# A fused LSTM, Mamba, attention and FFN block on eight cores: new orders in the norm and QKV stage and a moved C copy in the scan

## What was changed

- In the scan ScalarE's C copy of a row stands behind that row's second decay instead of ahead of it, and behind the work of the next chunk's front at the row's first tile. `bc_rest` uses the tile of `rstd`, and the mean is taken by a matmul with ones and a scale of 1/D in the logarithm.
- The K and V bias is loaded during Mamba, with the QKV weights; the Q bias and the float16 identity lie in the tile of w3, whose load is issued last in the block, behind the last pair and the last value.
- GpSimd selects the own quarter of `vT` by scalars (four products, three sums) instead of TensorE; it also scales all values, of which VectorE did four.
- ScalarE takes the first transposes after one square, loads no table by hand at the start of the block, and copies no own quarter; the second group's norm comes ahead of VectorE's first takes; the last two transposes come after three projections instead of four; the projection of the own quarter stands behind the first pair.

```diff
@@ -1130,13 +1129,13 @@
                 for r in range(ROWS):
                     j, n = r // DS, r % DS
                     for c in range(CI):
-                        if c == 0 and r:
-                            c_row(r)
                         if c >= (1 if r else 2):
                             decay(r, c)
                         if c == CI - 1 and r + 1 < ROWS:
                             decay(r + 1, 0)
                             b_row(r + 1)
+                        if c == 1 and r:
+                            c_row(r)
                         if j + 1 < NCH:
                             front(j + 1, n * CI + c)
                         z(j, n * CI + c)
@@ in mamba, smaller edits @@
-        rest = s.sb("bc_rest", [P, L])
+        rest = rstd
-        mean = s.sb("mean_m", [P, P])
-                            last = nc.tensor.matmul(ps_f[:, :], mean[:, :], sq[:, k, :], start=k == 0, stop=k == KD - 1)
+                            last = nc.tensor.matmul(ps_f[:, :], one[:, :], sq[:, k, :], start=k == 0, stop=k == KD - 1)
-                        nc.scalar.activation(rstd[:, :], ps_f[:, :], ACT.Ln, bias=1e-6).then_inc(S["ln"], 1)
+                        nc.scalar.activation(rstd[:, :], ps_f[:, :], ACT.Ln, scale=1.0 / D, bias=1e-6).then_inc(S["ln"], 1)
                         dve.wait_ge(S["bc"], j + 1)
+                        dve.wait_ge(S["xn"], (j + 1) * KD)
...
@@ -1723,10 +1727,13 @@
             @block.sync
             def _(sp):
                 sems.clear_last(sp)
-                sp.dma_start(bias[:, :], A["b_qkv"].broadcast_to([P, 3 * D])).then_inc(S["bias"], 16)
+                sp.dma_start(b_q, A["b_qkv"][:, 0:D].broadcast_to([P, D])).then_inc(S["bias"], 16)
                 sp.dma_start(ident16[:, :], A["ident16"]).then_inc(S["ident"], 16)
                 for dst, src, landed in late:
                     sp.dma_start(dst, src).then_inc(landed, 16)
+                sp.wait_ge(S["t"], TK)
+                sp.wait_ge(S["v_pool"], NT)
+                sp.dma_start(*last_in[0:2]).then_inc(last_in[2], 16)
 
             @block.gpsimd
             def _(pool):
@@ -1736,21 +1743,32 @@
                     nc.gpsimd.memset(vs[:, tiles, :, HD + 1:], 0.0).then_inc(S["pad"], 1)
 
                 pads(slice(0, G))
-                for length in lengths:
-                    pool.wait_ge(length.S["ready"], 1)
-                select_own(pool, nc, sel, lambda q: r[:, q * OT:(q + 1) * OT].unsqueeze(2), rq[:, :, :], rq_tmp[:, :, :], S["own_r"])
+                link = chain(pool, S["own_in"])
+                for q in range(PARTS):
+                    pool.wait_ge(S["turned"], q + 1)
+                    link(nc.gpsimd.tensor_scalar(own_part[:, :, :] if q else vTq[:, :, :], vT[:, :, q * OWN:(q + 1) * OWN],
+                                                 sel[:, q:q + 1], None, ALU.mult))
+                    if q:
+                        link(nc.gpsimd.tensor_tensor(vTq[:, :, :], vTq[:, :, :], own_part[:, :, :], ALU.add))
                 pool.wait_ge(S["alpha"], 1)
                 for i in range(G):
                     xi, n = vector(i)
                     nc.gpsimd.tensor_tensor(xi, xi, row(nh[:, n, :], HD), ALU.mult).then_inc(S["k_pool"], 1)
+                for length in lengths:
+                    pool.wait_ge(length.S["ready"], 1)
+                select_own(pool, nc, sel, lambda q: r[:, q * OT:(q + 1) * OT].unsqueeze(2), rq[:, :, :], rq_tmp[:, :, :], S["own_r"])
                 for i in range(G):
                     nc.gpsimd.tensor_tensor(vs[:, i, :, 0:HD], x[:, i, D:].rearrange("p (h d) -> p h d", d=HD),
                                             row(nh[:, 2 * i + 1, :], HD), ALU.mult).then_inc(S["v_pool"], 1)
                 pool.wait_ge(S["turn"], NT // 2)
-                pool.wait_ge(S["x"], NT + OT)
+                pool.wait_ge(lengths[1].S["sq"], G)
                 pads(slice(G, NT))
+                pool.wait_ge(S["alpha"], 3)
+                for i in range(G, NT):
+                    nc.gpsimd.tensor_tensor(vs[:, i, :, 0:HD], x[:, i, D:].rearrange("p (h d) -> p h d", d=HD),
+                                            row(nh[:, 2 * i + 1, :], HD), ALU.mult).then_inc(S["v_pool"], 1)
                 pool.wait_ge(S["pad"], 4)
-                pool.wait_ge(S["v_pool"], G)
+                pool.wait_ge(S["v_pool"], NT)
 
             @block.tensor
             def _(pe):
@@ -1775,21 +1793,10 @@
                                                 start=k == 0, stop=k == KD - 1)
                     last.then_inc(S["full"], 1)
 
...
@@ -1810,19 +1817,17 @@
 
                 turn(0)
                 turn(1)
-                pe.wait_ge(w_landed, 16)
-                for i in range(G):
+                pe.wait_ge(w_landed, 32)
+                for i in range(G - 1):
                     project(i)
                 turn(2)
                 turn(3)
-                project(4)
-                project(5)
-                select()
-                project(6)
-                project(7)
+                for i in range(G - 1, NT):
+                    project(i)
+                pe.wait_ge(S["ident"], 16)
+                turn_pair(0)
                 project_own()
-                pe.wait_ge(S["ident"], 16)
-                for i in range(TK):
+                for i in range(1, TK):
                     turn_pair(i)
 
             @block.scalar
@@ -1871,40 +1871,40 @@
-                act.preload_act_table_set("natural_log_exp_and_others")
-                lengths[0].squares(act)
+                lengths[0].square(act, 0)
                 take_turned(0)
                 take_turned(1)
-                for q in range(PARTS):
-                    nc.scalar.activation(pick[:, q, :], ident[:, :], ACT.Copy, scale=sel[:, q:q + 1]).then_inc(S["pick"], 1)
                 second.roots(act)
+                for i in range(1, G):
+                    lengths[0].square(act, i)
+                second.logs(act)
                 lengths[0].root(act)
-                second.logs(act)
                 second.factor(act)
                 square(0)
-                square(1)
                 act.wait_ge(lengths[0].S["sq"], G)
                 lengths[1].squares(act, second.S["v"])
                 take_turned(2)
                 take_turned(3)
+                lengths[1].root(act)
+                act.wait_ge(lengths[1].S["sq"], G)
+                square(1)
                 square(2)
                 square(3)
-                lengths[1].root(act)
-                act.wait_ge(lengths[1].S["sq"], G)
-                take_own()
                 alpha(0)
+                for q in range(PARTS):
+                    nc.scalar.activation(pick[:, q, :], ident[:, :], ACT.Copy, scale=sel[:, q:q + 1]).then_inc(S["pick"], 1)
                 square(4)
                 square(5)
                 high(0)
                 square(6)
                 high(1)
                 square(7)
-                square(8)
-                alpha(1)
                 take_pair(0)
                 high(2)
+                square(8)
                 take_pair(1)
                 high(3)
+                alpha(1)
                 for i in range(G, TK):
                     take_pair(i - 2)
                     if i not in HIGH_DVE:
@@ -1985,54 +1979,51 @@
                 second.statistics(dve)
-                lengths[0].size(dve)
                 second.limit(dve)
                 for i in range(G):
                     second.weigh(dve, i)
+                    if i == 1:
+                        lengths[0].size(dve)
                 lengths[0].bound(dve)
                 second.slope(dve)
-                dve.wait_ge(S["bias"], 16)
+                dve.wait_ge(w_landed, 32)
+                second.shifted(dve)
                 take(0)
                 take(1)
-                second.shifted(dve)
+                sums(0)
                 take(2)
-                sums(0)
+                lengths[1].size(dve)
                 take(3)
                 sums(1)
-                lengths[1].size(dve)
+                lengths[1].bound(dve)
                 sums(2)
+                take(4)
                 sums(3)
                 sizes(0)
-                lengths[1].bound(dve)
+                take(5)
                 scales(0)
-                take(4)
                 sums(4)
-                take(5)
+                take(6)
                 sums(5)
                 lower(0)
-                take(6)
+                take(7)
                 sums(6)
                 lower(1)
-                take(7)
+                take(8)
                 sums(7)
-                take(8)
+                lower(2)
                 sums(8)
                 sizes(1)
-                lower(2)
+                lower(3)
                 scales(1)
                 scaled(4)
                 scaled(5)
-                lower(3)
-                scaled(6)
                 for i in range(G, TK):
                     if i in HIGH_DVE:
                         high(i)
```

(62 more changed lines are left out.)

## The program it belongs to

```python
def _mamba_forward(x, norm_w, W_in, conv_w, conv_b, W_x, w_dt, b_dt, A_log, D_param, W_out):
    xn = _rmsnorm(x, norm_w)
    x_proj, z = jnp.split(xn @ W_in, 2, axis=-1)
    xc = jax.nn.silu(_causal_depthwise_conv(...))
    ...
    def step(h, inp):
        a, bx, c = inp
        h = a * h + bx
        y = jnp.sum(h * c[:, None, :], axis=-1)
        return (h, y)
...
ada = t_emb @ w_ada + b_ada
xn = layer_norm(logmap0(x))
xm = expmap0(xn * (1 + sc_msa) + sh_msa)
q = _to_heads(plin(xm, w_q, b_q))
k = _to_heads(plin(xm, w_k, b_k))
v = _to_heads(plin(xm, w_v, b_v))
qt, kt, vt = (logmap0(q), logmap0(k), logmap0(v))
attn = jax.nn.softmax(jnp.einsum('bhqd,bhkd->bhqk', qt, kt) / math.sqrt(HD), axis=-1)
```

## The kernel as it stood

| | us |
|---|---|
| median of 3 runs | 773.11 (772.84 to 773.8) |
| the profiled execution: its own time | 775.63 |
| its span, slowest core (core 2) | 773.8 |
| spans of the 8 cores | 746.4, 754.0, 773.8, 771.5, 763.7, 763.5, 765.3, 765.5 |
| their mean granted TensorE clocks | 0.897, 0.898, 0.816, 0.816, 0.851, 0.850, 0.844, 0.844 |
| scan, first and second chunk (core 2) | 279 to 406, 406 to 535 |
| `norm_qkv` (core 2) | 546.8 to 602.4 |

### Profiler output for the unedited kernel

The page is one execution under the profiler, slowest core; times in us unless marked ns, Lnnn a source line. Parts: engine busy times, 40 slices in busy tenths (PEclk is TensorE's granted clock), DMA queues, the critical chain, the costliest instruction groups (busy, mean ns, idle before and its releaser), DMA issues. The chain is left out here.

```text
span 773.8 us, 16739 instructions; the slowest of 8 cores (746.4 to 773.8 us)
## 1 busy us (share of the span) xinstructions
PE 626.9 (81%) x5991; PEld 373.0 (48%) x6000; DVE 550.0 (71%) x1138; ACT 434.8 (56%) x1176; POOL 270.0 (35%) x287
## 2 busy tenths in 40 slices
PE   5978899999969988898865988778784896193998
PEld 2445589998863333333212443224353223082887
DVE  2966668778855488768979999899656294735733
ACT  2477767777753755545674555654436894524432
POOL 0300011111101088666876799785030000001432
PEclk9867778889988778787686999999785687575999
DMA  7320000000001000000000000000399000000000
GB/s 191 118 82 3 3 3 4 5 4 4 4 4 42 0 1 0 1 0 0 0 0 2 0 1 0 1 1 0 82 331 328 25 1 0 0 1 3 1 2 14
DMA packets 12921, 24.47 MB, mean 32 GB/s; under 512 B 3232, under 2 KB 7840, under 8 KB 12832
## 3 DMA queue, kind: packets, MB, share of 16 engines
q1 hardware_dynamic: 12832, 23.34, 9.9%
HBM read 23.07 MB, written 0.26 MB: 30 GB/s over the span
## 5 line engine op out<-in xcount | busy, mean ns | idle before, releaser
L1190 POOL TENSOR_TENSOR hc<-hh,cb 128x512 f32<-128x512 f32 x126 | 164.5, 1325 | 51.6 <-DVE hh L1336 46.8
L980 PE MATMUL ps_y<-hc,ident 128*128 128x512 f32 x256 | 152.1, 695 | 18.2 <-POOL hc L1190 14.7
L1095 ACT ACTIVATE ps_a<-dt,a_neg 128x512 f32<-128x512 f32 x128 | 86.8, 690 | 48.5 <-DVE hh L1336 47.6
L1336 DVE TENSOR_TENSOR_SCAN hh<-ps_a,bx 128x512 f32<-128x512 f32 x64 | 76.2, 1213 | 23.2 <-ACT ps_a L1095 22.9
L980 PEld LDWEIGHTS ps_y<-hc,ident 128*128 128x128 f32 x256 | 50.0, 213 | 81.7 <-POOL hc L1190 57.6
L1336 DVE TENSOR_TENSOR_SCAN hh<-ps_a,state,bx 128x512 f32<-128x512 f32 x64 | 78.9, 1270 | 4.5 <-ACT ps_a L1095 3.9
L500 POOL TENSOR_TENSOR hf<-og,tc 128x62 f32<-128x62 f32 (+2 forms) x66 | 21.1, 320 | 167.3 <-ACT tc L482 119.5
L1302 DVE TENSOR_TENSOR bx<-uu,ps_r 128x1536 f32<-128x1536 f32 x31 | 53.7, 1733 | 1.7 <-PE ps_r L889 1.5
L1171 POOL TENSOR_TENSOR bx<-uu,b 128x512 f32<-128x512 f32 x31 | 39.3, 1269 | 33.2 <-ACT b L1087 31.0
L398 PE MATMUL ps_o<-h,wq 128*128 128x32 f16 (+3 forms) x1216 | 48.9, 178 | 0.0
L431 PE MATMUL ps_if<-h,wq 128*128 128x64 f16 (+1 forms) x1024 | 43.9, 200 | 3.9 <-DVE h L530 0.4
(11 more groups left out here) (441 smaller groups left out, 1440.1 us busy)
## 6 DMA issues: line engine op xcount, KB each, us to landing
g_h<-in_h1T SPq DMA_DIRECT2D x1, 4096.0 KB, 26.7
g_h<-in_h2T SPq DMA_DIRECT2D x1, 4096.0 KB, 35.6
w_f<-in_w_f SPq DMA_DIRECT2D x2, 1024.0 KB, 9.0
w_ada<-in_w_ada SPq DMA_DIRECT2D x1, 1536.0 KB, 6.1
xT<-in_xT SPq DMA_DIRECT2D x2, 512.0 KB, 8.9
wx<-in_Wx SPq DMA_DIRECT2D x2, 512.0 KB, 10.2
wh<-in_Wh SPq DMA_DIRECT2D x1, 1024.0 KB, 11.9
w_in<-in_w_in SPq DMA_DIRECT2D x1, 1024.0 KB, 7.8
```

The source lines that it names most:

```text
L980: nc.tensor.matmul(ps_y[:, c, :], ident[:, :], hc[:, c, :], start=False, stop=n == DS - 1, skip_group_check=True).then_inc(S["y"], 1)
L1095: nc.scalar.activation(ps_a[:, i % 2, :], dt[:, j, c, :], ACT.Exp, scale=a_neg[:, c, n:n + 1]).then_inc(S["ab"], 1)
L1190: nc.gpsimd.tensor_tensor(hc[:, c, :], hh[:, r % 2, c, :], cb[:, r % 3, :], ALU.mult).then_inc(S["hc"], 1)
L1336: nc.vector.tensor_tensor_scan(hh[:, r % 2, c, :], ps_a[:, i % 2, :], bx[:, r % 2, c, :], state[:, n, c:c + 1] if j else 0.0, ALU.mult, AL ...
```

## Timing with the edit

Run time went down by 2.7%.

The changed kernel takes 752.4 us (median of 10 runs) beside 773.0 us (10 runs) of the one before on the same chip: a ratio of 0.9731, 95% interval 0.9682 to 0.9780, faster by 20.6 us. The ratio leaves out the executions in which a lower granted clock made one die slower than the other.

What follows compares the result with a forecast made beforehand. The prediction took TensorE as nearly full in the first chunk's convolution rows, VectorE as bounding the second chunk and SyncE's held issues the norm and QKV stage. 773.1 - 4.5 - 6.5 = 762.1 us; 8 times in 10 between 754 and 769 us.

Steps and rivals of the forecast that it cites:

- The scan's term: Scan: VectorE's 25.6 us of waits for decays shrink once the C copy stands later; 4.5 us gained.
- a sixth of it: Scan: share of VectorE's 25.6 us of decay waits taken as the gain, put at 4.5 us.
- nearly full: Scan's first chunk, convolution rows: TensorE, busy 106.69 of 127.00 us, makes an earlier scan mostly wait later.
- the second chunk was VectorE's: Scan, second chunk: called VectorE-bound, with no gain of its own counted.
- the late tanh: Scan, convolution rows: TensorE loses 0.9 us in a row as the tanh freeing its bank stands behind the C copy.
- The norm and QKV stage: Stage behind the scan: 6.5 us gained, not 10, as SyncE issues its last transfer only at 595.99 to 597.1.
- 10 us of shorter engine work: Norm and QKV stage: engines would end some 10 us earlier than 602.1, where the last copy ends.
- GpSimd's seven passes: Norm and QKV stage: seven GpSimd passes of 128x512, about 9 us, mostly in time in which it sat idle.
- the selection matmul: Norm and QKV stage: 4.37 us of TensorE goes, for which ScalarE sat idle 6.80 us.
- the bias wait: Norm and QKV stage: a wait of 2.21 us for the bias goes.
- The rival, a lower clock: Whole kernel: denser TensorE loses 0.04 of granted clock, gives back 13.5 us, ends at 775 us; slower at all 0.04.

## Afterwards

### Why the forecast had the sign right and the size wrong

The main cause of the measured outcome: in each row of the scan ScalarE ran the C copy, which waits for a row that TensorE makes late, ahead of the tanh and the second decay, which were ready or nearly so. With that copy alone moved behind them the kernel went from 756.8 to 742.2 us (ratio 0.9807), and with everything else of the change but not that, to 751.2 us (0.9923). 14.6 of some 20 us are this one reordering.

**The scan's term was mis-sized: 4.5 us forecast, 14.6 measured.** The forecast saw that VectorE waited 25.6 us for decays and counted a sixth of it, as TensorE was "nearly full" in the convolution rows of the first chunk, "so an earlier scan there mostly waits for it later", and the second chunk was VectorE's. The failed step is that a share of busy time was read as a bound, and that what holds in a few rows was taken for the whole scan. The stretch that was read, 127 us with TensorE busy for 107, was not the chunk: that lasted 152.0 us, with TensorE busy for 121.6. On a core at a granted clock of 0.77 before and 0.78 after, the chunk went from 151.5 to 143.7 us, while TensorE's busy time fell by 3.5 us only (121.5 to 118.0).

Row by row, from one product with B on VectorE to the next, the forecast is right in four rows and wrong in the others. The four hold the convolution's last matmuls and the projection behind them, and on that core they went from 39.9 to 35.0 us. TensorE was busy for 36.9 us of them before, by the modelled ends of its matmuls, and for 34.8 of 35.0 us after: there it is now the limit. What these rows had lost was the late tanh. In one of them, 10.13 us long, the C copy waited 2.47 us for TensorE, the tanh stood behind the copy, and TensorE then stood idle for 0.95 us until the tanh had freed its bank. With the copy moved behind the tanh but left ahead of the decay, these four rows went, on a core at full clock, from 36.0 to 32.7 us, of the 31.8 us that they take in the changed kernel. VectorE's wait of 3.30 us for the second decay in such a row looked larger, but cost less.

In the other eleven rows of the chunk the late decay was what counted. One of them went round like this: VectorE's product with B ended, ScalarE copied the next B row, TensorE made the C row only after that copy (it had waited 1.09 us for it), ScalarE copied the C row and worked on the front, only then came the second decay, VectorE's second scan waited 1.33 us for it, and the next product with B stood behind that scan. Without the C copy ahead of the decay that row went from 7.56 to 6.87 us. Moving only the tanh ahead of the copy took such a row to 7.35 us, and all eleven from 98.0 to 97.4 us; with the decay ahead as well they took 93.3 us.

A part of this was the clock. In the fifth row of the first chunk the mean granted clock was 0.78 before and 1.00 after on that core, and the row went from 7.64 to 6.26 us; the dip was there on every core before, came back when the copy was put back, and was gone on seven of eight cores with the copy moved alone. The eighth took 139.5 us for the chunk where the others took 137.7 to 137.8. So some 1.4 to 1.7 us of the chunk's 9 us came by way of the clock. Why the order of one copy decides whether it dips was not tested.

The Trainium skill, page "PSUM — Partial Sum Buffer", section "Engine vs sequencer instructions", states that the queues of ScalarE, VectorE and GpSimd are strict FIFO and that matmuls keep program order. The traces agree for ScalarE: in one row the C copy waited 2.47 us and started at 328.56, and the second decay behind it, whose bank was free since the fourth scan of the row before, started only at 330.19.

**The second chunk was taken as VectorE-bound with nothing to win; it gave 5.7 us.** It is VectorE-bound, but on one core VectorE waited ten times for decays in it, 3.6 us in all, and 0.17 us each time in the plain rows. A scan that has waited also loses its overlap with the scan ahead of it, so such a row cost 0.27 to 0.29 us more. Five of the fifteen spaces between its rows shrank by that much, six by 0.19 to 0.77 us, and four by nothing; in two of these a short addition of VectorE already stood where the wait would have been. The fifteen spaces together give 5.0 us. The forecast put this at nothing.

**The late tanh was right, as a part, and its size was luck.** The forecast named one loss, that TensorE waits 0.9 us in a convolution row for the tanh behind the copy. With the copy moved behind the tanh but left ahead of the decay the kernel was faster by 4.6 us. The forecast's 4.5 us is near that, but it was worked out as a sixth of 25.6 us, which is 4.3, and no row gave the sixth. It took this part for the whole.

**The norm and QKV stage: size nearly right (6.5 us forecast, 7 us in the stage, 5.6 us in the time), reason wrong, so the near hit is luck.** The forecast counted 10 us of shorter engine work and held 3.5 us of it back because SyncE, blocked by full queues, would issue w3 only at the old end of its issues. In the trace after, SyncE is free 36.7 us after the stage's start, where it had taken 50.3 us before: w3's own issue, held for 11.43 us before, is no longer among the held ones. It issues w3 10 us later, in 0.38 us: it waits for the last pair, as the code asks. The step that was overlooked is one of order on TensorE: the last projection stands behind the first pair, TensorE idles 4.38 us for that pair, and the second group of scales waits for the projection. With the projection ahead of the pair the stage fell from 48 to 45.5 us, 9.7 us below the mean of 55.2 us before, which is the 10 us that the forecast had counted for the engines; the kernel's time showed no further gain from it (ratio to before 0.9773, beside 0.9731). GpSimd's seven passes took 10.5 us where 9 us were counted. What the forecast had right: the selection matmul, with ScalarE idle 6.80 us beside it, and the bias wait are gone. The bias wait was larger than the 2.21 us read from the slowest core. On core 1 of the kernel before it was 5.08 us, and with it that core's stage was the longest, 57.5 us:

```profile
543.95 1.41 DVE L1924 SCALAR_TENSOR_TENSOR x_qkv<-ps_qkv,n_r,vs 128x512 f32<-128x512 f32 x2 [5.08 <-DMA vs<-in_b_qkv]
```

After the change VectorE waits on no core for a bias, and all eight stages are within 0.3 us of each other.

**A loss that was not forecast.** The changed kernel puts w3 last, and on one core VectorE in the attention stage then waits for it (waits on core 4 after, 577 to 612 us):

```profile
DVE low_bits L2113 <- DMA g_w<-in_w3T: 2.9, 1, 2.9
```

It was 0 to 2.9 us by core, and TensorE's last step behind it waited 4.0 to 7.0 us where it had waited 1.5 to 4.0 us before. This gives back part of the stage's 7 us, which fits that the change without the moved copy is worth 5.6 us in the time; that no other loss is in the difference was not shown.

**The rival, a lower clock, did not come.** In the profiled executions the slowest core ran at a mean clock of 0.816 before and 0.837 after, the second chunk shortened by the same 5.7 us on all cores, and on the second chip most cores ran near 0.90 with the copy in the old place and in the new one. The one change of the clock that the traces tie to the new order went the other way, in the fifth row.

### What to carry to other kernels

On an engine that works in order, put work whose inputs are there ahead of work that waits for another engine's late result, most of all if that result depends in turn on what stands behind the wait. A busy share of 80 to 90% on an engine does not show that it bounds a stage: compare the stage row by row, and in each kind of row follow the releases around once, to see whether they come back to where they began. The longest wait on record need not be the one that costs: in the convolution rows 0.95 us of TensorE's idle time decided, beside 3.30 us of VectorE's. Add small waits up over the rows before calling them nothing; ten waits came to 3.6 us here and cost 5. And where a stage is shortened, look at which transfer the next one then waits for.

### What the runs showed of the hardware

Scans with no wait between them overlap: four take 4.80 us, where one is recorded with 1.27 us, so one starts every 1.2 us. A wait of 0.17 us ahead of a scan therefore cost a row without other work 0.27 to 0.29 us. The Trainium skill, page "VectorE: DVE Perf Modes", section "Two Vector instructions with no wait between them", calls an instruction held when it starts only after every earlier Vector instruction has finished. By that definition these scans are not held: in the trace each starts before the one ahead of it has ended.

SyncE's issue of a transfer of 16 KB took 12.09 us behind two of 4 MB, while the 1 MB of w3, issued 10 us after the queues had let SyncE go, took 0.38 us to issue and 11.1 us to land. So the time that an issue is held did not go by its own size, and a free SyncE did not mean an early landing.
